# Four self-attentions with 16 heads of width 8: keys padded per head, queries shared by four heads, value products in 32-column tiles

**Profiler page.** One profiled execution on the slowest core, in us unless ns is written; L12 is line 12 of the kernel. 1 busy time (PEld: TensorE's weight loads), 2 busy tenths in 40 slices (PEclk: granted clock), 3 DMA queues, 4 the chain that ended last, 5 costly groups with the idle time before them and its releaser, 6 DMA issues. The chain is left out here.

```text
span 1198.1 us, 13505 instructions; the slowest of 8 cores (1191.0 to 1198.1 us)
## 1 busy us (share of the span) xinstructions
PE 1023.8 (85%) x4651; PEld 621.6 (52%) x4651; DVE 713.5 (60%) x1445; ACT 510.4 (43%) x1008; POOL 91.0 (8%) x84
## 2 busy tenths in 40 slices
PE   1799978959999889989994899958978998889888
PEld 0466533634555345545652366526934555578557
DVE  3555478485663456677636666476556755587454
ACT  1234434314344547675431234312354653685342
POOL 3200030040000100000004000040000001000300
PEclk9899979786999999999997899978999998999899
DMA  3000010010000000000000000000000002000300
GB/s 108 1 1 1 1 74 27 1 70 1 1 1 1 21 0 1 1 1 1 1 28 27 1 1 1 24 23 1 1 8 0 1 1 101 1 2 1 149 1 5
DMA packets 3356, 20.61 MB, mean 17 GB/s; under 512 B 653, under 2 KB 1114, under 8 KB 2522
## 3 DMA queue, kind: packets, MB, share of 16 engines
q1 hardware_dynamic: 3290, 19.75, 4.7%
HBM read 19.62 MB, written 0.13 MB: 16 GB/s over the span
## 5 line engine op out<-in xcount | busy, mean ns | idle before, releaser
L1412 PE MATMUL ps<-p,v 128*128 128x512 f32 (+6 forms) x944 | 362.8, 480 | 3.3 <-DVE p L1476 3.3
L1537 ACT ACTIVATE p<-ps 128x512 f32<-128x512 f32 (+6 forms) x392 | 197.9, 508 | 332.3 <-PE ps L1396 157.3
L501 PE MATMUL ps<-idle,identity_b 128*128 128x512 bf16 x603 | 177.7, 412 | 13.2 <-PEq L1614 9.2
L1412 PEld LDWEIGHTS ps<-p,v 128*128 128x128 f32 x944 | 160.9, 194 | 38.1 <-DVE p L1476 9.7
L1450 DVE TENSOR_REDUCE guard_thin<-ps 128x1 f32<-128x512 f32 (+4 forms) x256 | 122.2, 495 | 90.9 <-PE ps L1350 63.4
L1393 PE MATMUL ps<-q_heads,k_parts 128*128 128x512 f32 (+4 forms) x288 | 152.1, 542 | 7.5 <-DVE q_heads L1464 6.5
L1486 DVE RECIPROCAL sums<-sums 128x128 f32<-128x128 f32 x86 | 81.5, 947 | 71.2 <-ACT sums L1515 70.5
L1388 PE MATMUL ps<-q_high,k_both 128*128 128x512 f32 (+4 forms) x184 | 109.0, 593 | 2.3 <-DVE q_low L1459 2.2
L1347 PE MATMUL ps<-k_parts,q_heads 128*128 128x512 f32 (+4 forms) x256 | 105.0, 425 | 0.7 <-DVE guard_thin L1450 0.3
L1450 DVE TENSOR_REDUCE guard_wide<-ps 128x1 f32<-128x512 f32 (+1 forms) x128 | 82.2, 655 | 18.3 <-PE ps L1347 12.5
L501 PEld LDWEIGHTS ps<-idle,identity_b 128*128 128x128 bf16 x603 | 54.3, 105 | 69.8 <-issue 42.7
(11 more groups left out here) (321 smaller groups left out, 1510.6 us busy)
## 6 DMA issues: line engine op xcount, KB each, us to landing
v<-in_L_ffn_gate_up SPq DMA_DIRECT2D x1, 2816.0 KB, 14.5
weights_odd<-in_L_ffn SPq DMA_DIRECT2D x1, 2135.0 KB, 8.7
weights_odd<-in_L_attn SPq DMA_DIRECT2D x1, 2113.0 KB, 8.4
weights_odd<-in_L_xattn SPq DMA_DIRECT2D x1, 2050.0 KB, 8.0
weights_odd<-in_L_ffn SPq DMA_DIRECT2D x1, 1540.0 KB, 8.2
weights_odd<-in_L_xattn SPq DMA_DIRECT2D x1, 1359.0 KB, 5.8
weights_even<-in_L_xattn SPq DMA_DIRECT2D x1, 832.5 KB, 4.3
weights_odd<-in_L_attn_g SPq DMA_DIRECT2D x1, 816.5 KB, 4.2
```

The source lines that it names most:

```text
L501: e.matmul(self.ps[:, bank, :], self.identity_b[:, :], self.idle[:, :], start=True, stop=True, skip_group_check=True)
L1412: last = e.matmul(ps[:, VALUE_BANK + g % 2, first:first + m], co.v[0:keys, self.v_cols(pos, t)], co.p[0:keys, n % 4, place], start=opens a ...
L1537: e.activation(co.p[0:keys, n % 4, 0:m], bank, ACT.Exp, scale=self.scale).then_inc(s["probs"], 1)
```

**Timings so far.**

| what | value |
|---|---|
| median of 3 runs | 1203.01 us (1199.91 to 1210.74) |
| profiled execution: span of the slowest core | 1198.1 us (cores from 1191.0 to 1198.1) |
| median less that span | 4.9 us |
| PE busy | 1023.8 us, 85% |
| DVE busy | 713.5 us, 60% |
| ACT busy | 510.4 us, 43% |
| POOL busy | 91.0 us, 8% |
| instructions | 13505 |

**Task.**

```
L0_attn : softmax(q k^T / sqrt(8) + slope_h (i - j), causal) v; q, k, v and the output with biases
L1_attn : gamma_h softmax(alpha_h q k^T / (0.72 sqrt(8)) + beta_h) (v (1 + ka)), all keys;
          ka: a small network of the mean q and the mean k of each of the 16 heads
L2_attn : global: causal, keys and values of 4 heads made from a latent of 32
          local : a window of 32 keys, keys and values of 4 heads
          both  : q, k = rope(q), rope(k), then q and k divided by their root mean square per head
```

**Modification.** The four stages leave `Attention` for a new class `Narrow`. What differs:

- **Queries** of four heads share a tile (`q_unit`): 4 quadrants of 32 rows, quadrants 0 and 1 the high part, 2 the low part, 3 the rows for maximum and position, 8 rows for each of the four heads. In the stages that take a maximum the first four units hold two heads each, and every guard changes only rows 96 to 127.
- **Keys** are padded per head (`pad`): the tile of a chunk of four heads times a 0/1 column that keeps one head. The first chunk is padded by DVE and ACT, the others by POOL (12 of 512 columns in a stage); in the rope stages DVE makes four pads and all heads use them.
- **No maximum** in the two L2 attentions (`bounded`): no score, no reduce, no guard. ACT takes two banks with each exponential.
- **Score**: two tiles go to neighbouring banks, and one reduce of DVE covers both.
- **Values**: `v_narrow` has 32 columns for each head (8 features and ones). A *round* is four heads and one key tile: four float32 products, each to its own 32 partitions of one bank (`tile_position=(0, 32 * j)`). Probabilities wait in 16 (or 10 double) buffers.
- **Ending** of four heads: ACT lifts one bank, PE turns it four times, DVE takes a reciprocal of the sums (a column per head and tile) and multiplies; the last one goes tile by tile, is turned back, and goes through ACT to the product with `wo`.
- **Rope roots** are computed with tokens on rows: q and k are projected a second time in this layout, squares on ACT, sums and one reciprocal over 80 columns, spread by DVE (q) and POOL (k), turned by PE.
- **Memsets**: none in the four stages. `guard_narrow` and `v_narrow` are set once in the first block. `guard_thin` becomes a buffer of the thin stages, and L3_xattn clears it at its start.
- **Start**: one more DMA (`quadrants`, 1536 columns) and its cast; `spreading` shrinks from 1536 to 384 columns. Warm products: 4 + 3 before the first scores, one beside each score of the first unit, none in the rest of the loop.

```diff
@@ spreading() / quadrants()
+    for name, quads in (("q_high", (0, 1)), ("q_low", (2,)), ("k_high", (0, 2)), ("k_low", (1,))):
+        m = np.zeros((4, 32, 4, 32), np.float32)
+        for quad in quads:
+            m[:, np.arange(32), quad, np.arange(32)] = 1
+        p.add("quad_" + name, m.reshape(128, 128))
@@ class Core
-        self.guard_thin = sb("guard_thin", [128, 2, NT, 128])
+        self.quads = sb("quads", [128, quadrants().width], F32R)
+        self.v_narrow = sb("v_narrow", [128, NT * BANK])
+        self.guard_narrow = sb("guard_narrow", [128, 2, NT, 128], F32R)
@@ Attention.fill
         if not self.wide:
+            if not self.relu:
+                e.memset(co.guard_thin[:, :, :, :], 0.0)
             e.memset(co.q_heads[:, 0:4 * N].bitcast(F32), 0.0).then_inc(s["padded"], 1)
@@ class Narrow
+SCORE_LEAD, GUARD_LAG, ROUND_LAG, ENDING_LAG, SPREAD_LEAD = 3, 1, 2, 2, 4
+WARM_PARTS, WARM_FIRST, WARM_STEP, WARM_CLOSE = 4, 3, 1, 4
+        self.units = [tuple(range(h, h + 4)) for h in range(0, HEADS, 4)]
+        if not bounded:
+            self.units = [(0, 1), (2, 3), (4, 5), (6, 7)] + self.units[2:]
+        self.buffers = 10 if bounded else 16
+        self.value_banks = (4, 5) if bounded else (6, 6)
...
+    def gpsimd(self, e):
+        if self.rope:
+            e.wait_ge(s["q_roots_spread"], 1)
+            for t in range(NT):
+                at = 6 * N + 864 + 4 * t
+                last = e.tensor_copy(self.k_roots()[:, t * 128:t * 128 + 128].rearrange("p (q g d) -> p q g d", q=4, d=8),
+                                     co.o[:, at:at + 4].unsqueeze(1).unsqueeze(3).to_broadcast([128, 4, 4, 8]))
+            last.then_inc(s["k_roots_spread"], 1)
+            return
+        for c in range(1, 4):
+            e.wait_ge(s["k_kept"], c)
+            if c == 3:
+                e.wait_ge(s["expo"], self.first_expo[self.chunk_units(1)[0]])
+            chunk = co.k_chunks[:, c % 2 * N:c % 2 * N + N]
+            for j in range(4):
+                e.tensor_scalar(self.pad(4 * c + j), chunk.bitcast(F32), co.c("quad_columns")[:, 2 + j:3 + j], 1.0,
+                                ALU.mult, ALU.mult).then_inc(s["pads_p"], 1)
...
+    def attend_tensor(self, e):
...
+            elif kind == "score":
+                if n in self.first_score:
+                    self.operand_wait(e, self.first_score.index(n))
+                if n >= 2:
+                    e.wait_ge(s["maximum"], n - 1)
...
+            elif kind == "value":
+                r = x[1]
+                c, kt = self.rounds[r]
+                e.wait_ge(s["probs"], self.round_after[r] + 1)
...
+                for j in range(4):
+                    h = 4 * c + j
+                    n, at = self.place[(h, kt)]
+                    last = e.matmul(ps[32 * j:32 * j + 32, self.value_banks[c % 2], first:first + wide],
+                                    self.value_tile(h, kt), self.probs(n)[:, at:at + wide], start=r % NT == 0,
+                                    stop=r % NT == NT - 1, skip_group_check=True, tile_position=(0, 32 * j))
+                last.then_inc(s["valued"], 1)
...
+    def attend_vector(self, e, link):
+                e.tensor_reduce(out, ps[:, 2 * (n % 2):2 * (n % 2) + 2, 0:wide], AX.X, ALU.max, negate=True)\
+                    .then_inc(s["maximum"], 1)
...
+                    link(e.reciprocal(inverse, bank[:, :, 8]))
@@ SUBLAYERS
-    ("L0_attn", 0, dict(wide=False, pattern="causal", scale=8 ** -0.5, alibi=True, norm={})),
+    ("L0_attn", 0, dict(narrow=True, pattern="causal", scale=8 ** -0.5, alibi=True, norm={})),
-    ("L1_attn", 3, dict(wide=False, alpha=True, value_scale=True, norm={})),
+    ("L1_attn", 3, dict(narrow=True, alpha=True, value_scale=True, norm={})),
-    ("L2_attn_g", 6, dict(wide=False, pattern="causal", scale=8 ** -0.5, grouped=True, rope=True, latent=True,
+    ("L2_attn_g", 6, dict(narrow=True, pattern="causal", scale=8 ** -0.5, bounded=True, rope=True, latent=True,
-    ("L2_attn_l", 6, dict(wide=False, pattern="local", scale=8 ** -0.5, grouped=True, rope=True,
+    ("L2_attn_l", 6, dict(narrow=True, pattern="local", scale=8 ** -0.5, bounded=True, rope=True,
@@ build
+                sp.dma_start(core.v[:, 0:quadrants().width], dram["quadrants"]).then_inc(core.consts_loaded, 16)
+                pool.memset(core.guard_narrow[:, :, :, :].bitcast(F32), 0.0)
+                pool.memset(core.v_narrow[:, :], 1.0)
-                dve.wait_ge(core.consts_loaded, 64)
+                dve.wait_ge(core.consts_loaded, 80)
+                dve.tensor_copy(core.quads[:, :], core.v[:, 0:quadrants().width])
```

More of the change, by code:

```diff
@@ L127, in by_head, with quadrant_columns @@
+    p.add("identity_r", np.eye(128, dtype=np.float32))
+    return p
+def quadrant_columns():
+    q, head = np.arange(128) // 32, np.arange(128) % 32 // 8
+    a, b = (q == 1).astype(np.float32), np.where(q == 1, -1, q != 3).astype(np.float32)
+    return np.stack([a, b] + [(head == j).astype(np.float32) for j in range(4)], 1)
 def by_head(w, order):
@@ L398 @@
 SIGNALS = [
[L399 to L404, removed]
-]
+    "step_v", "variance", "deviation", "normed", "turned", "features", "out", "relu", "high", "low", "score", "maximum",
+    "guard_turned", "guarded", "expo", "probs", "valued", "lifted", "projected", "copied", "added",
+]
+STAGE_SIGNALS = dict(
+    narrow=["alpha_ready", "beta_split", "spread", "v_made", "v_kept", "q_kept_s", "q_kept_v", "pads_s", "pads_v", "pads_p",
+            "k_kept", "o_turned", "o_scaled", "o_back", "o_kept", "rows_made", "root_turned", "q_roots_spread", "k_roots_spread", "latent",
+            "latent_kept", "rope_in", "rotated", "squared", "mean_square", "root", "divided", "ka_tensor", "ka_vector",
+            "ka_scalar", "ka_moved"],
+    attention=["ctx_ready", "filled", "ones_filled", "padded", "pair_projected", "ctx_rotated", "taken_v", "taken_s",
+               "rounded", "operand_ready", "guard_ready", "finished", "keep_loaded", "keep_turned", "keep_ready", "picked",
+               "own_ready", "own_features"],
+    experts=["logits", "shifted", "exps", "gates", "gates_turned", "gates_kept", "up", "hidden", "down", "summed",
+             "converted"],
+)
 class Core:
@@ new lines, in narrow_sublayer, with _ @@
+def narrow_sublayer(core, load_next, clear, key, number, norm, narrow, keep_h=False, add_h=False, **kinds):
+    sub = Sublayer(core, key, number)
+    s, w = sub.s, sub.w
+    at = Narrow(sub, **kinds)
+    nm = Norm(sub, next_table=None if at.rope or at.value_scale else ACT.Exp, gain=w("g") if "g" in sub.at else None,
+              keep=core.h if keep_h else None, source=core.h if add_h else core.x, **norm)
+    into = core.h if keep_h or add_h else core.x
+    with core.nc.Block() as block:
+        @block.sync
+        def _(sp):
+            load_next(sp)
+            if at.value_scale:
+                ka_sync(sub, sp)
+        @block.gpsimd
+        def _(pool):
+            clear(pool)
+            at.gpsimd(pool)
+        @block.vector
+        def _(dve):
+            link = chained(dve, s["step_v"])
+            dve.wait_ge(core.loaded[key], 16)
+            nm.vector(dve, link)
+            at.project_vector(dve, link)
+            at.attend_vector(dve, link)
+            at.output_vector(dve, link, into)
+            if add_h:
+                flat = lambda a: a[:, :, :].rearrange("p i d -> p (i d)")
+                dve.tensor_tensor(flat(core.x), flat(core.x), flat(core.h), ALU.add).then_inc(s["added"], 1)
+        @block.scalar
+        def _(act):
+            act.wait_ge(core.loaded[key], 16)
+            nm.scalar(act)
+            at.project_scalar(act)
+            at.attend_scalar(act)
+            core.load_table(act, ACT.Sqrt, 2 * number + 1)
+        @block.tensor
+        def _(pe):
+            pe.wait_ge(core.loaded[key], 16)
+            nm.tensor(pe)
+            at.project_tensor(pe)
+            at.attend_tensor(pe)
+            at.output_tensor(pe)
@@ L2242, in clear @@
             def clear(pool):
[L2243 removed]
+                nums = core.set_nums[(number + 1) % 2]
                 assert nums == list(range(nums[0], nums[-1] + 1))
```

690 lines of the change are left out of this document (652 added, 38 removed).

**Outcome.** The edit saved 16.2% of the run time.

The changed kernel takes 1010.8 us (median of 4 runs, 1007.4 to 1012.1) against 1206.9 us of the kernel before on the same chip: a ratio of 0.838, 95% interval 0.832 to 0.844. The forecast was 1040 us with a range of 975 to 1100. The profiled execution spans 1005.6 us on its slowest core, 192.5 less than the 1198.1 before; the forecast had 163. So the sign, the range and most of the size hold, and the term of which the prediction said that it could move the sum by 105 us was mis-sized.

A forecast was written before the change was run, and what follows sets the result against it. PE was taken to bound the four loops, busy all the time at full clock. Norms -45, projections -31, loops -85.5, ends -4, elsewhere +2.3 make -163 from 1198.1: span 1035, median 1040 us, range 975 to 1100.

The forecast's parts named there:

- The price of a round: Value products of four heads in four column tiles: eight passes fill five slots, 87.6 us over the four stages.
- full overlap: Rival for the value products: all four tiles run together, values 35 us instead of 87.6, total 987 us; chance 0.24.
- change of tiling: PE changes its tiling twice a round of value products: 0.25 us a visit, 16 us for 64 rounds.
- The loops as PE time: Loops over heads in the four stages cost what PE's instructions cost: together 229.9 us, 91.5 less than before.
- Other PE terms: In the four loops: guards 0.4 us, spreads 0.9 or 0.67, ending transposes 0.5 each, expo product with mask 0.25.
- Norms: Norms of the four stages: without POOL's memsets DVE no longer stands still, 45 us less in sum.
- Projections: Stretch before each loop: 2 us less in L0 and L1 each, 15 and 12 less in L2; sum 31 less.
- POOL's pads: Key pads on POOL in L0 and L1: 1.1 us each, four take 4.4 us, hidden ahead of the scores.
- Rival D: Value passes overlap as forecast, but POOL's pads are late: 35 us more, 1075 us; chance 0.08.
- Ends, start: Stage ends: 1 us less each, 4 in all; kernel start: 1.3 us more for a larger DMA and cast.
- Rival E: Value passes in column tiles hide neither weight load nor tail, 0.35 us for each of 512: 1272 us; chance 0.04.

The follow-up runs named there:

- single-tile run: Changed kernel with three of a chunk's four value rounds in L0, L1 and L2 global sent to column tile 0 alone; ratio 0.885 to the kernel before.
- run with short maxima: Changed kernel with DVE's reduce for the maxima of L0 and L1 reading only 64 columns of each score tile; 995.7 us against 1010.5 unchanged.
- 128 columns: Changed kernel with each value product taking 128 columns of weights again and no column tile; ratio 0.912 to the kernel before.
- the one attempt to hold it there: Changed kernel with idle products added ahead of the waits for guards and maxima in L0 and L1; ratio 0.838 to the kernel before, unchanged 0.836.
- 6, 3, 6 and rope: Changed kernel with scores, guards and spreads at leads 6, 3, 6 and more idle products ahead of both L2 loops; 993.4 us against 1010.5 unchanged.
- the memsets: Changed kernel with POOL clearing 16384 columns of unused buffer space at the start of each of the four stages; ratio 0.864 to the kernel before.

**Why the prediction was right, and where it was wrong.**

**The price of a round (wrong).** This step failed: "Only the second pass of one head and the first of the next can be together, so eight passes fill five slots". Eight passes take 1.00 us, not 2.15, and the single-tile run shows that it is the tile, not the width of the weights, that lets them run together. The order of the starts, from which the step was argued, was read in rows that have one tile only and can't say what four do. With its tiling the round was put at 2.40 us and costs 1.18. The prediction had given full overlap a chance of 0.24. The Trainium skill ("TensorEngine Tiling (Array Packing)", Key Properties) says that different tiles execute in parallel, which these rows now show, 1.00 against 3.55 us. The 0.25 us for the change of tiling was nearly right (0.32, of which 0.08 on the way in and 0.10 on the way out are seen in the neighbours' starts).

**The loops as PE time (wrong for L0 and L1).** With the measured round in place of the assumed one, the forecast's own sums become 60.3 us for L1's loop (79.8 - 16 x 1.22), 60.0 for L0, 36.8 for L2 global and 30.7 for L2 local. Measured were 85.1, 69.9, 36.5 and 38.0. L2 global took all of the gain. In L1, 11.6 us of the missing 24.8 are time in which PE is idle (85.1 - 73.5), and the rest is about what the half clock takes: an estimate from the mean clock is 85.1 x (1 - 0.85) = 12.8, an upper one, since idle time loses nothing by a lower clock. In L0 it is 8.3 idle and at most 69.9 x 0.09 = 6.3, against 9.9 missing. The prediction named this ("if PE, given less to do, waits for ACT or DVE through the two-deep banks") and gave it no price. The wait is not at the banks: 6.6 us of it are for the maxima at the guards, and the run with short maxima got 7.4 back in L1. So in L1 the rounds were 19.5 us cheaper than forecast, and waits and half clock, for which the sum had no term, cost some 24 us more; the hit of -39.6 is a coincidence. The faster rounds did not bring these waits, as the runs with slow rounds have them too, nor most of the half clock (0.90 with a single tile, 0.92 to 0.93 with 128 columns, on loops of 114 to 119 us).

The error was already in the first reading, "PE is busy all the time at full clock, so they cost what PE's instructions cost". Among the instructions of the old loop of L1 are 34 idle products, of which the records cover 11.2 us:

```profile
L501 PE MATMUL ps<-idle,identity_b 128*128 128x512 bf16 x34 | 11.2, 414 | 0.0
```

The prediction left them out of the new sum. The new list has none there, and PE is idle for 11.6 us. That the old products stood in waits of this kind is likely, and no run took them out to show it.

What the clock costs is shown for L2 local (38.0 against 24.1 us for the same products) and, less widely, for L1: in the profiled execution the same 313 instructions of PE, with 11.3 and 11.2 us idle, take 82.1 us at a granted clock of 0.88 on core 0 and 86.3 at 0.82 on core 1. That it accounts for all of the rest in L0 and L1 is argued only; the one attempt to hold it there did not shorten the whole.

**Other PE terms (too dear).** At full clock L2 local's loop is 24.1 us against 30.7. A pair of product and mask, forecast at 0.25, is 0.20 us (from 644.09 to 644.29 on core 3 of the run with 6, 3, 6 and rope), 3.2 us less for 64, about half of the difference. The two causal loops, after waits and clock, come out some 5 us under their sums as well.

**Norms (right, a little small).** Every norm has its `xn` in 0.87 to 1.12 us and no memset, 52.4 us less where 45 were forecast, because the operations around `xn` were held up too.

**Projections (right in the rope stages).** The first expo of L2 global comes 15.3 us after `xt` and of L2 local 14.1, forecast 18.5 and 17. In L1 they are 5.8 shorter, not 2. In L0 they are 4.2 longer, where nine spread products ran at 0.43 us each, at half clock.

**POOL's pads (right).** Rival D doesn't arise: a pad is 0.67 us where 1.1 was assumed, and no wait of PE on one is listed.

```profile
50.21 2.70 POOL L2110 TENSOR_SCALAR k_pads<-k_chunks,consts 128x512 fp32r<-128x512 f32 x4 [45.53 <-ACT k_chunks L2241]
```

**Ends, start (right in the sum).** Ends -3.8, forecast -4, but not -1 each: -4.3 in the two L2 stages and +0.5 in the others. Start +1.5 in the mean of the cores, forecast +1.3.

**Rival E** (loads and tails exposed, 1272 us) has nothing for it: no pass in a tile costs more than one outside (0.44 and 0.43 us).

**What to carry to other kernels.**

Small float32 products that share a key tile belong in different column tiles: four of them, two passes each, then cost little more than one. But price a loop's waits (here score, maximum, guard) beside the instructions of the engine that seems to bound it: they were 11 us in L1 whether a round took 1.00 or 3.55 us, and a profile in which idle products fill such waits shows the engine as busy. And look at the clock of each loop: a few idle products in the gaps ahead of one gained 8 to 14 us on the cores that had it at half, the same inside the loop gained nothing. And a stage that comes out exactly as forecast still needs its terms looked at one by one.

**What the runs showed that was not expected.**

- The same stage with the same instructions takes one of a few definite times, and the cores of one execution differ: L2 local 47.4, 51.4, 55.9 or 61.4 us, by whether and how long the granted clock stood at 0.50. In the changed kernel's core 3 PE was busy 37.3 of 38.0 us and the clock stayed at 0.50 for 28 of them at least (648 to 676), so a PE that the profile calls busy does not always get its full clock. After the filled gaps it was 1.00 on all cores, and so it was after the memsets, with the gaps left as they were.
- Passes in one tile are no cheaper for having 32 columns of weights in place of 128: 3.55 and 3.43 us for eight (the second from 288.91 to 292.57, less the next product's 0.23).
- How long POOL's memsets hold DVE is not a matter of their sum alone: `xn` took 8.45 us beside memsets of 1.80, 6.93 and three of 1.80 us, and 12.62 beside those of the kernel before.
